# A conv transformer block with experts: new row layout for the depthwise conv, big transfers one at a time, copies one batch later

**Trace summary.** The page is one execution under the profiler, slowest core; times in us unless marked ns, Lnnn a source line. Parts: engine busy times, 40 slices in busy tenths (PEclk is TensorE's granted clock), DMA queues, the critical chain, the costliest instruction groups (busy, mean ns, idle before and its releaser), DMA issues.

```text
span 1712.8 us, 28001 instructions
## 1 busy us (share of the span) xinstructions
PE 1327.4 (77%) x7417; PEld 965.9 (56%) x7418; DVE 671.0 (39%) x1896; ACT 599.5 (35%) x1295; POOL 582.3 (34%) x648
## 2 busy tenths in 40 slices
PE   2677869588977887879877878637887889999944
PEld 2364644344444453445444657526787779999922
DVE  3354552025211311332333464664333334444455
ACT  3244442114221121232123344424454445556500
POOL 3222020000000000000076077775777777666610
PEclk9989999899999999999999986867999999999955
DMA  5791524843374757444664441242332323332288
GB/s 61 132 317 50 166 87 132 228 133 98 97 241 137 215 157 224 148 129 135 187 197 141 134 149 48 87 158 79 106 91 84 87 84 91 88 87 84 71 272 316
DMA packets 226504, 236.55 MB, mean 138 GB/s; under 512 B 57337, under 2 KB 191151, under 8 KB 225022
## 3 DMA queue, kind: packets, MB, share of 16 engines
q1 hardware_dynamic: 209534, 201.81, 41.7%
q0 software_dynamic: 16896, 33.86, 5.8%
HBM read 133.28 MB, written 107.94 MB: 141 GB/s over the span
## 4 chain that ended last, share of the span: by engine, by line
PE 57%; DVE 10%; issue 9%; DMA 9%; ACT 7%; POOL 4%; SPq 4%; DVEq 0%; POOLq 0%; ACTq 0%
PE ps L829 18%; PE ps L948 9%; PE ps L842 4%; PE ps L958 4%; PE ps L719 4%; PE ps L753 3%; PE ps L735 3%; POOL expert_out L595 3%; DMA arena<-conv_in 3%; DMA arena<-expert_out 2%; PE ps L705 2%; PE ps L709 2%; SPq L350 2%; PE ps L889 2%; ACT arena L668 2%
## 5 line engine op out<-in xcount | busy, mean ns | idle before, releaser
L582 POOL DMA_INDIRECT rows_dram<-arena x256 | 249.7, 975 | 738.7 <-DVE arena L1436 653.4
L829 PE MATMUL ps<-arena 128*128 128x512 f32 x768 | 375.2, 614 | 40.3 <-DMA arena<-conv_in 40.3
L595 POOL DMA_INDIRECT expert_out<-arena x272 | 268.0, 985 | 115.2 <-issue 96.5
L948 PE MATMUL ps<-arena 128*128 128x128 f32 x2176 | 268.5, 277 | 0.0
L948 PEld LDWEIGHTS ps<-arena 128*128 128x128 f32 x2176 | 255.0, 193 | 1.4 <-issue 0.3
L829 PEld LDWEIGHTS ps<-arena 128*128 128x128 f32 x768 | 139.8, 197 | 163.3 <-issue 120.4
L1165 ACT COPY arena<-arena 128x512 f32 x272 | 168.2, 618 | 60.2 <-DVE arena L1511 27.4
L1524 DVE TENSOR_TENSOR arena<-arena,ps 128x512 f32<-128x512 f32 x136 | 93.6, 688 | 243.1 <-ACT arena L1160 239.3
L958 PE MATMUL ps<-arena 128*128 x1088 | 143.9, 276 | 0.4 <-issue 0.4
L1160 ACT ACTIVATE arena<-ps 128x512 f32<-128x512 f32 x136 | 81.2, 597 | 176.3 <-PE ps L948 176.2
L735 PEld LDWEIGHTS ps<-arena 128*128 128x128 f32 x512 | 80.8, 203 | 98.1 <-DVE arena L1224 54.1
(11 more groups left out here) (160 smaller groups left out, 1576.5 us busy)
## 6 DMA issues: line engine op xcount, KB each, us to landing
conv_in<-arena SPq DMA_DIRECT2D x12, 2312.0 KB, 21.1
arena<-conv_in SPq DMA_DIRECT2D x96, 289.0 KB
arena<-windows SPq DMA_DIRECT2D x192, 128.0 KB
conv_out<-arena SPq DMA_DIRECT2D x96, 256.0 KB, 5.5
arena<-conv_out SPq DMA_DIRECT2D x12, 2048.0 KB, 11.7
arena<-rows_dram SPq DMA_DIRECT2D x272, 65.0 KB
arena<-expert_out SPq DMA_DIRECT2D x32, 512.0 KB, 6.0
arena<-in_x_dram SPq DMA_DIRECT2D x4, 2048.0 KB, 8.0
```

What stands on the lines that cost most here:

```text
L582: nc.gpsimd.indirect_dma_start(rows_dram[:, :], bass.IndirectOffsetOnAxis(ap=slot[:, b % 2, k, t:t + 1], axis=0), tokrows[:, b % 2, t], No ...
L595: nc.gpsimd.indirect_dma_start(expert_out[:, :], bass.IndirectOffsetOnAxis(ap=xrow[:, u, k, C:C + 1].bitcast(I32), axis=0), yr[:, u % YRIN ...
L829: product = nc.tensor.matmul(ps[:, g % 2, :], band[:, u, (2 * dx + dy) * PT * BW:(2 * dx + dy + 1) * PT * BW], grid[:, :, dy:dy + GA, dx:d ...
L948: last = nc.tensor.matmul(ps[:, 2 * (u % 2) + n // 2, at_col:at_col + 128], w_up[:, u % 2, k, n * 128:(n + 1) * 128], xt[:, u % 2, k], sta ...
```

**Timings so far.**

- time, median of 3 runs: 1722.34 us (1722.24 to 1723.26)
- time of the profiled execution: 1714.57 us
- its span: 1712.8 us
- TensorE busy over the span: 1327.4 us (77%)
- TensorE busy in 240 to 960 us (the conv groups): 587.5 of 720 us
- granted TensorE clock in 240 to 960 us: 0.93 to 0.96 by stage
- DMA share in 240 to 960 us: 0.54 to 0.57 by stage
- expert stage, 1150 to 1636 us: TensorE busy 415.97 us

**Reference program.**

```python
qkv = _conv(x, w_qkv, 'VALID')                                   # 1x1, 128 -> 384 channels
agg = _conv(qkv, w_dw, [(2, 2), (2, 2)], groups=w_dw.shape[0])   # 5x5 depthwise
agg = _conv(agg, w_pw, 'VALID', groups=48)                       # 1x1 in 48 groups of 8 channels
ms = jnp.concatenate([qkv, agg], axis=1)                         # 16 heads of qkv, 16 of agg
...
kv = jnp.einsum('bhnd,bhne->bhde', k, v)                         # k, q: relu; v has a column of ones
out = jnp.einsum('bhnd,bhde->bhne', q, kv)
out = out[..., :-1] / (out[..., -1:] + EPS)
out = _conv(out, w_proj, 'VALID')                                # 256 -> 128, then scale and shift
...
x = x + _L0_conv_ref(_ln_c(x), ...)
t = _to_tokens(x)
t = t + _L0_ffn_ref(_ln_t(t), ...)                               # top 2 of 16 experts
```

**Change tried.** The 4x4 positions are numbered x first instead of y first. The weight windows are stored straight into their table, so the copy from band_dram to windows is gone. Outermost dimensions of the group loads change: the band load from 4 to 32, the patch load from 16 to 128 rows. The three stores of conv_in of images 2 and 3, and the loads of agg kinds 1 and 2 of images 0, 1 and 2, have one to three groups between them. In the key-value batches ScalarE and VectorE copy a conv group after the keys or values of the next batch. In the second halves of images 0 and 1 the turns of the last two blocks of tokens have PSUM banks of their own (2 and 6) and don't wait for the normalised rows of the block before.

```diff
@@ -63,9 +63,7 @@
     dw_order = nc.dram_tensor("dw_order", [3, C, KS * KS], F32, kind="Internal").ap()
     pw_turned = nc.dram_tensor("pw_turned", [DIM, 3 * C], F32, kind="Internal").ap()
     pw_order = nc.dram_tensor("pw_order", [3, C, DIM], F32, kind="Internal").ap()
-    windows = nc.dram_tensor("windows", [3 * HEADS, 2 * PT * DIM * TW * BW], F32, kind="Internal").ap()
-
-    band_dram = nc.dram_tensor("band_dram", [2 * PT, 3 * C, TW * BW], F32, kind="Internal").ap()
+    windows = nc.dram_tensor("windows", [2, 3 * C, PT, TW * BW], F32, kind="Internal").ap()
 
     with ExitStack() as ctx:
         def sb(name, shape, dt=F32):
@@ -221,7 +219,9 @@
 
             two, j = n // 3, n % 3
             y0, z0 = 1 - 2 * two // PT // 2, 1 - 2 * two % PT // 2
-            return qkv[:, j, 2 * two:2 * two + 2].rearrange("p s (y x) -> p s y x", x=GO)[:, :, y0:y0 + GA, z0:z0 + GA]
+            at_x = 2 * two % PT
+            pair = qkv[:, j].rearrange("p (x y) n -> p y x n", y=PT)[:, 2 * two // PT, at_x:at_x + 2]
+            return pair.rearrange("p s (y x) -> p s y x", x=GO)[:, :, y0:y0 + GA, z0:z0 + GA]
 
         def qkv_made(n):
 
@@ -234,7 +234,7 @@
             if half == 1:
                 return agg[:, j, pos].rearrange("p (y x) -> p y x", x=GA)
             y, z = PT - 1 - pos // PT + PADW, PT - 1 - pos % PT + PADW
-            g = qkv[:, j, (y % PT) * PT + z % PT].rearrange("p (y x) -> p y x", x=GO)
+            g = qkv[:, j, (z % PT) * PT + y % PT].rearrange("p (y x) -> p y x", x=GO)
             return g[:, y // PT:y // PT + GA, z // PT:z // PT + GA]
 
         def token_block(half, j, n):
@@ -276,7 +276,7 @@
 
         def x1_bank(b, n):
 
-            return 4 if mixed(1, b) else 2 + 2 * (n % 2)
+            return {NB - 2: 2, NB - 1: 6}.get(n, 4) if mixed(1, b) else 2 + 2 * (n % 2)
 
         def rows_bank(b):
 
@@ -334,11 +334,11 @@
             sp.dma_start(rows_dram[E * CAP:].rearrange("(i p) w -> p i w", p=128),
                          pad[:, :].rearrange("p (i w) -> p i w", i=1).broadcast_to([128, IDLE, ROW])).then_inc(sm("idle_stored"), 16)
 
-            def store_conv_in(b):
+            def store_conv_in(b, kinds):
 
                 sp.wait_ge(sm("qkv_act"), (b + 1) * (QKV // 2))
                 sp.wait_ge(sm("qkv_dve"), (b + 1) * (QKV // 2))
-                for j in range(3):
+                for j in kinds:
                     sp.dma_start(conv_in[kind_rows(j), :, bass.ds(b * OG, OG)], qkv[:, j])\
                         .then_inc(sm("conv_in_stored"), 16)
 
@@ -347,12 +347,8 @@
             for s in range(2 * PT):
                 for j in range(3):
                     win = taps[:, j].rearrange("p (y x) -> p y x", y=TW)[:, :, s * DIM:s * DIM + BW]
-                    sp.dma_start(band_dram[s, kind_rows(j)].rearrange("c (y x) -> c y x", y=TW), win)\
+                    sp.dma_start(windows[s // PT, kind_rows(j), s % PT].rearrange("c (y x) -> c y x", y=TW), win)\
                         .then_inc(sm("band_stored"), 16)
-
-            sp.wait_ge(sm("band_stored"), 16 * 2 * PT * 3)
-            sp.dma_start(windows.rearrange("g (s w) -> g s w", s=2 * PT),
-                         band_dram.rearrange("s (g c) w -> g s (c w)", c=DIM)).then_inc(sm("windows_stored"), 16)
             def next_image(b):
 
                 sp.wait_ge(sm("ln_turned"), b * NB + NB)
@@ -361,18 +357,19 @@
 
             with sp.Fori(0, B // 2) as b:
                 next_image(b)
-                store_conv_in(b)
+                store_conv_in(b, range(3))
 
             def window_rows(g, dx):
-                rows = windows[g:g + 1, dx * PT * DIM * TW * BW:(dx + 1) * PT * DIM * TW * BW]
-                return bass.AP(rows.tensor, rows.offset, [[BW, PT], [TW * BW, PT * DIM], [1, 8 * BW]])
+
+                rows = windows[dx, g * DIM:(g + 1) * DIM]
+                return bass.AP(rows.tensor, rows.offset, [[TW * BW, DIM * PT], [BW, PT], [1, 8 * BW]])
 
             def load_group(g):
                 s, own, u = g // GROUPS, g % GROUPS, g % RING
                 for dx in range(2):
 
                     sp.dma_start(band[:, u, dx * 8 * BW:(dx + 1) * 8 * BW], window_rows(own, dx)).then_inc(sm(f"group_in{u}"), 16)
-                sp.dma_start(patch[:, u], conv_in[own * DIM:(own + 1) * DIM, :, 2 * s * OG:2 * (s + 1) * OG].rearrange("i s n -> s i n"))\
+                sp.dma_start(patch[:, u], conv_in[own * DIM:(own + 1) * DIM, :, 2 * s * OG:2 * (s + 1) * OG].rearrange("i s n -> (i s) n"))\
                     .then_inc(sm(f"group_in{u}"), 16)
 
             def load_agg(b, kinds):
@@ -397,34 +394,44 @@
                     sp.wait_ge(sm(f"aggr_stored{u}"), 16 * len(range(u, past, RING)))
 
             next_image(B // 2)
-            sp.wait_ge(sm("windows_stored"), 16)
+            sp.wait_ge(sm("band_stored"), 16 * 2 * PT * 3)
             sp.wait_ge(sm("conv_in_stored"), 16 * 3 * 3)
             for g in range(RING):
                 load_group(g)
             serve(0, 6)
-            store_conv_in(B // 2)
-            serve(6, 30)
-            store_conv_in(B - 1)
-            serve(30, 40)
+            for j in range(3):
+                store_conv_in(B // 2, (j,))
+                serve(6 + j, 7 + j)
+            serve(9, 30)
+            for j in range(3):
+                store_conv_in(B - 1, (j,))
+                serve(30 + j, 31 + j)
+            serve(33, 40)
             sp.wait_ge(sm("kv_done0"), B * batches(0))
             sp.wait_ge(sm("qr_ready"), B * NB)
             sp.wait_ge(sm("conv_in_stored"), 16 * 3 * (B + 1))
             all_stored(2 * HEADS)
-            load_agg(0, (1, 2))
-            serve(40, 50)
+            load_agg(0, (1,))
+            serve(40, 42)
+            load_agg(0, (2,))
+            serve(42, 50)
             all_stored(GROUPS)
             load_agg(0, (0,))
             serve(50, 56)
             pause(sp, sm("kv_done1"), NB)
-            load_agg(1, (1, 2))
-            serve(56, 66)
+            load_agg(1, (1,))
+            serve(56, 59)
+            load_agg(1, (2,))
+            serve(59, 66)
             pause(sp, sm("num_done1"), UNITS)
             load_agg(1, (0,))
             serve(66, 82)
             pause(sp, sm("kv_done1"), 2 * NB)
             all_stored(GROUPS + 2 * HEADS)
-            load_agg(2, (1, 2))
-            serve(82, 96)
+            load_agg(2, (1,))
+            serve(82, 84)
+            load_agg(2, (2,))
+            serve(84, 96)
             pause(sp, sm("num_done1"), 2 * UNITS)
             all_stored(2 * GROUPS)
             load_agg(2, (0,))
@@ -866,7 +873,7 @@
                 def turn(n):
                     pe.wait_ge(sm("x1_added1"), b * NB + n + 1)
                     ring = 1 if mixed(1, b) else 2
-                    if n >= ring:
+                    if n >= ring and not (mixed(1, b) and n >= NB - 2):
                         pe.wait_ge(sm("rows_ready"), b * NB + n + 1 - ring)
                     for q in range(4):
                         at_x = b * TOK + (4 * n + q) * 128
@@ -1017,7 +1024,9 @@
                     nc.scalar.copy(vt[:, n % 2, 0:nq, 0:128],
                                    ps[:, 5 - 2 * (n % 2), 0:128 * nq].rearrange("p (q c) -> p q c", q=nq))\
                         .then_inc(sm(f"vt_ready{half}"), 1)
-                evacuate(1)
+                if n:
+                    evacuate(1)
+            evacuate(1)
             if between:
                 between()
             if half:
@@ -1193,6 +1202,9 @@
                 nc.vector.tensor_copy(vt[:, n % 2, 0:nq, 0:128],
                                       ps[:, 5 - 2 * (n % 2), 0:128 * nq].rearrange("p (q c) -> p q c", q=nq))\
                     .then_inc(sm(f"vt_ready{half}"), 1)
+                if n:
+                    evacuate(1)
+            if half == 0:
                 evacuate(1)
             if half:
                 if between:
```

**Effect.** The kernel now needs 5.6% less time.

The changed kernel takes 1625.38 us (median of 4, 1622.8 to 1628.95) against 1722.29 us: the ratio is 0.9442, 95% interval 0.942 to 0.9464. The profiled execution took 1622.8 us, its span is 1621.0 us. Of the four executions of the kernel with the big transfers in a row again (in the experiments) one took 2043.4 us at a granted clock of 0.644 against 0.92 in the others, and its time is left out.

What follows compares the result with a forecast made beforehand. TensorE was taken to set the pace between 240 and 960 us; 30 (loads) + 30 (copies) + 5 (turns) = 65 us, less about 5 us shifted, gave 1722 - 60 = 1662 us, range 1638 to 1692 us in 8 of 10 cases.

Steps and rivals of the forecast that it cites:

- 5 us that would shift elsewhere: Deduction from the summed TensorE gains between 240 and 960 us: about 5 us for waits that shift to the next resource.
- the late copy: Key-value batches, L719: 40.0 us of waits in 25 places; copying one batch later, under the convolution, takes away 30 us.
- the layout: Conv groups' loads: band loads spread over more rows should help a little, with no size of its own.
- the alternation: Conv groups' loads: groups between big transfers cut the longest stall, 11.9 us, to a few; agg stalls vanish; 30 of 40.3 us.
- the turns in their own banks: L873: TensorE waits 18.4 us in six places; four may lose their wait, for a gain of 5 us.
- the chain of norm and logits behind it stays: L873: reason given for only 5 us of gain though four of six waits, 3.1 us each, may go.
- The copy of the weight windows in DRAM: The copy of the windows is off the path, so removing it gains nothing.
- The way to the other side: Second agg kind too late for three images' second halves: 35 us each, 105 us against 60 gained, 1767 us; slower 0.05.

**Why the prediction was too small.**

The direction and the place were right: TensorE set the pace between 240 and 960 us, and taking its waits there moved the end. The kernel gained 96.1 us where 60 were forecast, so its 1625.4 us fell below the range of 1638 to 1692 us. The forecast summed waits that would go: 30 us for the loads of the conv groups, 30 us for the copies that held up the key-value product, 5 us for the turns of the last token blocks, less 5 us that would shift elsewhere.

The main cause of the gain is that TensorE lost 75.3 us of idle time in the four halves with conv groups (first halves of images 2 and 3, second halves of images 0 and 1). By cause its waits there fell by 23.4 us for the loads, 40.0 us for the copies and 12.8 us for the turns. That sums to 76.2 us, so hardly any of it shifted. And its products there took 15.3 us less, for which the forecast had no term: some 8 us because TensorE worked at half clock for 31.5 us instead of 48.4 us, and some 7 us that the 25 waits for copies had cost in the products around them (both estimates).

Four parts of the change share the gain. Undone one at a time, they cost: the late copy 22.0 us, the layout 20.8 us, the own PSUM banks of the last two turns 21.0 us, the alternation of big transfers and groups 12.4 us, each with some 5 us either way. These happen to sum to 76.2 us too; the other 20 us of the 96.1 are not shared out.

- **The step that failed most: the turns in their own banks were put at 5 us**, because "the chain of norm and logits behind it stays". That chain did not take the time over: the turns' waits fell by 12.8 us, and no other wait in those halves grew by more than 0.8 us. And a wait was counted by its length alone, where it costs a second time in the products behind it. With the banks undone the kernel took 1649.4 us, 21.0 us more by the ratios, and the granted clock was 0.50 behind the wait of 2.7 us, the 1.2 GHz level, and 0.53 behind that of 4.5 us; four records of the conv product took 3.62 us instead of 1.88 us. Filling those waits with products of the same length, with the wait left in, gave 11.2 of the 21.0 us back; in the profiled second halves it was 13.0 of 28.2 us. The Trainium skill, "TensorE: Matmul & The Clock Gate", section "What's actually happening", says that the default state of the clock is the throttled one and that activity releases it. The rows here agree, with 0.50 behind the wait and 1.00 with products in it.

The kernel before showed the second cost in its own timeline, after the longer wait of the two:

```profile
753.30 0.63 PE L873 MATMUL ps<-ident,x 128*128 128x128 f32 x4 [2.69 <-ACT arena L1132]
753.77 1.89 PE L829 MATMUL ps<-arena 128*128 128x512 f32 x4
...
763.13 1.09 PE L873 MATMUL ps<-ident,x 128*128 128x128 f32 x4 [4.47 <-ACT arena L1132]
764.01 3.62 PE L829 MATMUL ps<-arena 128*128 128x512 f32 x4
```

So the 21.0 us are the price in the finished kernel; the own banks alone were not tried on the kernel before.

- **Mis-sized: the layout, put at "a little" among the 30 us for the loads.** With the old layout put back alone the kernel took 20.8 us more, against 12.4 us for the alternation, which the forecast took for the main thing. The old layout with only its two band loads per group (the weights), outermost dimension 4, turned into four with 32 took 1626.43 us, ratio 0.9454 against 0.9442. So the cost was in how few outermost rows the band load had. The loads' waits were 31.7 us in the old layout, 19.4 us with the other band loads, 16.9 us in the changed kernel. In the first half of image 2 a thousand packets of the band loads took 14.7 us in the old layout, with four or five under way at once for most of it, against 7.9 us with the four loads and 7.5 us in the changed kernel. The Trainium skill, "DMA: Bandwidth & Descriptors", section "Why a DMA increments its semaphore by 16 and not by 1", says that the slowest dimension of the access patterns sets over how many of 16 engines a transfer goes, which by that rule is 4 before and 16 after. The packets agree: mostly four or five at once before, and more than six for 57% of the time after.

- **The alternation, groups between the big stores and loads, was read rightly, and over-sized.** It was to take the longest stall from 11.9 us to a few, to end the stalls at the agg loads and so to take 30 of 40.3 us of load waits. With the layout it left 16.9 us, none longer than 4.6 us and one of 3.4 us still behind an agg load; 23.4 us went. With the big transfers in a row again the loads' waits were 36.8 us, the longest 15.5 us. What stays comes from the big transfers: behind a 2.3 MB store two band loads took 9.04 us to issue, and the load behind them 9.72 us to land.

- **The late copy (a conv group copied out of PSUM behind the next batch's keys or values), 30 us, was about right in price, though not by its sum.** All 40.0 us of waits went, not 30 of them, and a batch now takes 5.2 us instead of 6.9 to 7.3 us. But groups reached sooner run into their loads. With this part alone the loads' waits rose from 40.3 to 59.1 us and the gain was 30.0 us; with this part undone they fell to 3.4 us and the price was 22.0 us. For such shifts the forecast had 5 us in all, so that its 30 us came near the price is in part luck.

- **The copy of the weight windows in DRAM is off the path: right.** The old layout that keeps this copy but splits the band loads ends within 2.1 us of the changed kernel, inside the intervals.

- **The way to the other side, agg kinds that come too late for the second halves, did not happen.** At the first product of the second halves of images 0 and 2 TensorE waited 0.8 us and at that of image 1 not at all, as before, and none of its waits there was for an agg load.

- **Not in the forecast: the parts behind the conv groups.** The second half of image 2 became 6.0 us shorter with the same products, with TensorE's busy time at 58.1 us against 65.5 and a granted clock of 0.88 against 0.79. The stretch from image 3's second half to the experts became 5.5 us longer, since GpSimd's scatter of token rows then ends the wait for the first tokens, 9.3 us against 4.7. The two nearly cancel.

**What to carry to other kernels.**

A wait of a matmul engine that sets the pace should be priced with the products behind it, too: look at how long the same products take right after such a wait, and at the granted clock there. Waits of one engine on different causes share time, so undo each part from the finished kernel as well as adding it alone; the late copy was worth 22 us one way and 30 us the other. And look at the outermost dimension of small, frequent loads before rearranging their order: splitting two loads into four gave 18.8 of the 20.8 us that the new layout was worth.

**What the hardware showed beyond expectation.**

- With the own banks undone, the granted clock was 0.50 in 698 to 704 us, behind a wait of 2.7 us, with TensorE busy for all 6 us; products without a reader in the same place kept it at 1.00. In the kernel before the same wait of 2.7 us was followed by four records in 1.89 us, and only the next one, of 4.5 us, by four in 3.62 us; what makes the difference was not tried.
- A DMA issue can block its queue: two band loads of 128 KB took 9.04 us to issue behind one 2.3 MB store, while three such stores in a row took 12.55 us to issue and the two band loads behind them 9.10 us in the kernel without alternation.
- Two more issues per group cost nothing that the intervals show (0.9454 against 0.9442): between big transfers four band loads took 1.72 us to issue, two took 1.10 us.
